# Edge features of the first message stage: computed in the send stage and stored, instead of in the message stage

### What is the reference?

```python
# L0: agg = segment_max(x[dst], src)
# L1, per edge:
h_src = node_features[src]
h_dst = node_features[dst]
msg_in = jnp.concatenate([h_src, h_dst, edge_features], axis=-1)    # 128 + 128 + 50
h = jax.nn.silu(msg_in @ msg_W1 + msg_b1)                           # 256 wide
messages = h @ msg_W2 + msg_b2
aggregated = jax.ops.segment_sum(messages, dst, num_segments=node_features.shape[0])
```

### What was edited?

The edge features' product with its weights, bias included, moves from edge1 to send. Send transposes the records it has loaded anyway, multiplies them with the weights (psE, psF), and ScalarE evicts the result and stores it to a new DRAM tensor `feats` (2 KB per edge pair of a partition and turn of edge1, 512 KB per turn of send). Edge1 loads it back, 256 KB per turn, in place of the 50 KB of records, and VectorE makes two additions where it made one: psH to the features, then that to the gathered rows. To make room in PSUM, send's psK and psX become single buffers, and the last 32 columns of its marks are summed after the loop (restp, restc) and no longer in a fourth bank.

```diff
 def send_phase(nc, S, a):
...
-        psK = [ph.bank(f"psK{k}") for k in range(2)]
-        psX = [ph.bank(f"psX{k}") for k in range(2)]
+        we = ph.sb("we", [P, H])
...
+        eT = ph.sbs("eT", 2, [P, 2, P])
+        fe = ph.sbs("fe", NF, [P, 2, 2, H])
+        psK, psX, psE = (ph.bank(n) for n in ("psK", "psX", "psE"))
+        psF = ph.ctx.enter_context(nc.psum_tensor("send_psF", [P, 2, 2 * H], F32))
...
+            for i in range(NM // KM):
+                wait(v, s_used, i - 1)
+                m = slice(i * KM, (i + 1) * KM)
+                v.tensor_tensor(restp[i % 2][:], S.iota[:].rearrange("p (k n) -> p k n", k=1).to_broadcast([P, KM, P]),
+                                over(S.mark_p[:, m], KM, P), ALU.is_equal)
...
+                if s == 0:
+                    act.wait_ge(s_F[b], r + 1)
+                    wait(act, s_kept[b % NF], (r * (DEEP // NF) + b // NF) * 16)
+                    act.activation(fe[b % NF][:], psF[:, :, :].rearrange("p k (q c) -> p q k c", q=2),
+                                   ACT.Copy).then_inc(s_f[b], 1)
...
+                elif s == 2:
+                    act.wait_ge(s_f[b], r + 1)
+                    act.dma_start(S.feats[bass.ds(g * 2, 2), :, :].rearrange("g p c -> p g c"),
+                                  fe[b % NF][:].rearrange("p q k c -> p q (k c)")).then_inc(s_kept[b % NF], 16)
+                else:
+                    o, n = two_before(b, r, DEEP)
+                    act.wait_ge(s_T[b], r + 1)
+                    wait(act, s_F[o], n)
+                    act.activation(eT[b % 2][:].rearrange("p q e -> p (q e)"), psE[:, 0:2 * P], ACT.Identity,
+                                   scale=own[:, 0:1], bias=own[:, 1:2]).then_inc(s_eT[b], 1)
+            runs(GT, [1, 1, 1, 0], DEEP, act, step)
...
+                elif s == 1:
+                    pe.wait_ge(s_eT[b], r + 1)
+                    wait(pe, s_f[o], n)
+                    for q in range(2):
+                        for k in range(2):
+                            c = slice(EP * k, EP * (k + 1))
+                            last = pe.matmul(psF[:, k, q * H:(q + 1) * H], eT[b % 2][c, q, :], we[c, :], start=True, stop=True)
+                    last.then_inc(s_F[b], 1)
+                elif s == 4:
+                    pe.wait_ge(s_rec[b], (r + 1) * 16)
+                    wait(pe, s_eT[o], n)
+                    for q in range(2):
+                        last = pe.transpose(psE[:, q * P:(q + 1) * P],
+                                            pl[b][:].rearrange("p k c -> p (k c)")[:, 2 * q * PC:2 * q * PC + P], S.ident[:])
+                    last.then_inc(s_T[b], 1)
...
-            runs(GT, [7, 8, 8], DEEP, pe, step)
+            runs(GT, [7, 8, 8, 8, 7], DEEP, pe, step)
...
 def edge1_phase(nc, S, a, agg):
...
+        ff = ph.sbs("ff", NB, [P, G2, H])
...
-                wait(sp, s_T[o], n)
-                sp.dma_start(pl[b % NB][:, :, 0:NE], rec[:, bass.ds(g * G2, G2), 0:NE]).then_inc(s_rec[b], 16)
+                wait(sp, s_in[o], n)
+                sp.dma_start(ff[b % NB][:].rearrange("p k c -> p (k c)"),
+                             S.feats[bass.ds(g, 1), :, :].rearrange("a p c -> p (a c)")).then_inc(s_ff[b], 16)
...
+                elif s == 4:
+                    v.wait_ge(s_H[b], r + 1)
+                    v.wait_ge(s_ff[b], (r + 1) * 16)
+                    v.tensor_tensor(ff[b % NB][:], psH[b % 2][:, :, 0:H], ff[b % NB][:], ALU.add).then_inc(s_part[b], 1)
                 else:
-                    v.wait_ge(s_H[b], r + 1)
+                    v.wait_ge(s_part[b], r + 1)
                     v.wait_ge(s_got[b], (r + 1) * 16 * G2)
-                    rows = fs[b % NB][:]
-                    v.tensor_tensor(rows, psH[b % 2][:, :, 0:H], rows, ALU.add).then_inc(s_in[b], 1)
-            runs(GT, [0, LAG, LAG, LAG, 2], DEEP, v, step)
+                    v.tensor_tensor(fs[b % NB][:], ff[b % NB][:], fs[b % NB][:], ALU.add).then_inc(s_in[b], 1)
+            runs(GT, [0, LAG, LAG, LAG, 2, 2], DEEP, v, step)
...
-                    act.activation(ohT[b % 2][:], psT[b % 2][:, 0:G2 * P], ACT.Copy)
-                    act.activation(eT[b % 2][:], psT[b % 2][:].bitcast(F32)[:, P:2 * P], ACT.Copy).then_inc(s_TT[b], 1)
+                    act.activation(ohT[b % 2][:], psT[b % 2][:, 0:G2 * P], ACT.Copy).then_inc(s_TT[b], 1)
...
-                    wait(pe, s_in[o], n)
+                    wait(pe, s_part[o], n)
...
-                    for k in range(G2):
-                        c = slice(EP * k, EP * (k + 1))
-                        last = pe.matmul(psH[b % 2][:, k, 0:H], eT[b % 2][c, :], we[c, k, :], start=False, stop=True)
...
-                    last = pe.transpose(psT[b % 2][:].bitcast(F32)[:, P:2 * P], pl[b % NB][:].rearrange("p k c -> p (k c)"), S.ident[:])
...
+        S.feats = dram("feats", (NT // 2, P, 4 * D))
```

More of the change, by code:

```diff
@@ L583, in send_phase @@
     with Phase(nc, "send") as ph:
-        DEEP, G, MQ = 8, 4, 4
-        MW = TE // MQ
+        DEEP, G, MQ, MW, NM, KM = 8, 4, 3, 512, NT // 16, 8
+        MAIN = MQ * MW
+        REST = TE - MAIN
+        H, NE, EP, NF = 2 * D, 50, 64, 4
         pl = ph.sbs("pl", DEEP, [P, G, PC])
@@ L592, in send_phase @@
         hotp = ph.sbs("hotp", 2, [P, P], BF16)
-        hotc = ph.sbs("hotc", 2, [P, TE], BF16)
+        hotc = ph.sbs("hotc", 2, [P, MAIN], BF16)
+        restp = ph.sbs("restp", 2, [P, KM, P], BF16)
+        restc = ph.sbs("restc", 2, [P, KM, REST], BF16)
         lane = ph.sb("lane", [P, 1])
@@ L598, in send_phase @@
         degb = ph.sb("degb", [P, P])
-        psK = [ph.bank(f"psK{k}") for k in range(2)]
-        psX = [ph.bank(f"psX{k}") for k in range(2)]
+        we = ph.sb("we", [P, H])
+        half = ph.sb("half", [P, 2])
+        own = ph.sb("own", [P, 2])
+        eT = ph.sbs("eT", 2, [P, 2, P])
+        fe = ph.sbs("fe", NF, [P, 2, 2, H])
+        psK, psX, psE = (ph.bank(n) for n in ("psK", "psX", "psE"))
+        psF = ph.ctx.enter_context(nc.psum_tensor("send_psF", [P, 2, 2 * H], F32))
+        s_w, s_wz, s_own = ph.sem("s_w"), ph.sem("s_wz"), ph.sem("s_own")
+        s_restv, s_used = ph.sem("s_restv"), ph.sem("s_used")
+        s_T, s_eT, s_F, s_f = (ph.sems(n, DEEP) for n in ("s_T", "s_eT", "s_F", "s_f"))
+        s_kept = ph.sems("s_kept", NF)
         s_rec, s_key, s_K, s_ohT = (ph.sems(n, DEEP) for n in ("s_rec", "s_key", "s_K", "s_ohT"))
@@ L614, in _ @@
         def _(sp):
+            sp.wait_ge(s_wz, 1)
+            for k in range(2):
+                sp.dma_start(we[PC * k:PC * k + NE, :], a.L1_gnn_msg_W1[2 * D:2 * D + NE, :]).then_inc(s_w, 16)
+                sp.dma_start(we[PC * k + NE:PC * k + NE + 1, :], a.L1_gnn_msg_b1.rearrange("(a d) -> a d", a=1)).then_inc(s_w, 16)
             def step(s, g, b, r):
+                wait(sp, s_T[b], r)
                 wait(sp, s_sent[b], r * 16 * G)
@@ L630, in _ @@
             pool.memset(zb[:], 0.0).then_inc(s_lane, 1)
+            pool.memset(we[:], 0.0).then_inc(s_wz, 1)
             def step(s, g, b, r):
@@ L647, in _ @@
             v.wait_ge(s_lane, 2)
+            v.tensor_scalar(half[:, 0:1], lane[:], float(EP), float(-PC), ALU.is_ge, ALU.mult).then_inc(s_own, 1)
+            v.wait_ge(s_own, 1)
+            v.tensor_tensor(half[:, 1:2], lane[:], half[:, 0:1], ALU.add).then_inc(s_own, 1)
+            v.wait_ge(s_own, 2)
+            v.tensor_scalar(own[:, 0:1], half[:, 1:2], float(NE), None, ALU.is_lt).then_inc(s_own, 1)
+            v.tensor_scalar(own[:, 1:2], half[:, 1:2], float(NE), None, ALU.is_equal).then_inc(s_own, 1)
             v.tensor_tensor(hotb[:], S.iota[:, 0:NBLK].rearrange("p (k n) -> p k n", k=1).to_broadcast([P, NJ, NBLK]),
@@ L665, in step @@
                     v.tensor_scalar(hotp[h][:], S.iota_b[:], S.mark_p[:, m], None, ALU.is_equal)
-                    v.tensor_scalar(hotc[h][:], col[:], S.mark_c[:, m], None, ALU.is_equal).then_inc(s_hot[h], 1)
+                    v.tensor_scalar(hotc[h][:], col[:, 0:MAIN], S.mark_c[:, m], None, ALU.is_equal).then_inc(s_hot[h], 1)
                 elif s == 3:
@@ L674, in step @@
                     wait(v, s_heard, g - 1)
-                    v.tensor_scalar(ohT[b % 2][:].rearrange("p k e -> p (k e)"), psK[b % 2][:, :], lane[:], None,
+                    v.tensor_scalar(ohT[b % 2][:].rearrange("p k e -> p (k e)"), psK[:, :], lane[:], None,
                                     ALU.is_equal).then_inc(s_ohT[b], 1)
             runs(GT, [0, 1, 0, 2], DEEP, v, step)
+            for i in range(NM // KM):
[3 more added lines that the diff above has]
+                                over(S.mark_p[:, m], KM, P), ALU.is_equal)
+                v.tensor_tensor(restc[i % 2][:], col[:, MAIN:].rearrange("p (k n) -> p k n", k=1).to_broadcast([P, KM, REST]),
+                                over(S.mark_c[:, m], KM, REST), ALU.is_equal).then_inc(s_restv, 1)
@@ L679, in _ @@
         @block.scalar
         def _(act):
+            act.wait_ge(s_own, 4)
             def step(s, g, b, r):
```

(80 more changed lines are left out.)

### What does the profiler show before the change?

How to read it: one execution, slowest core, us unless ns; L and a number is a source line. 1 busy time by engine, 2 the same in 40 slices (tenths; PEclk the granted TensorE clock), 3 DMA queues, 4 the chain that set the end, 5 groups by cost and what they waited for, 6 DMA issues and landing times. The chain is left out here.

```text
span 13222.5 us, 229631 instructions
## 1 busy us (share of the span) xinstructions
PE 9062.6 (69%) x51429; PEld 6811.3 (52%) x51626; DVE 7779.7 (59%) x18397; ACT 4272.6 (32%) x14053; POOL 8516.9 (64%) x9167
## 2 busy tenths in 40 slices
PE   8666666555555589799999998777777775444444
PEld 7555555444344478655555555545545474333333
DVE  9877777444334467566565554477777734333334
ACT  0322222111111156455555554455555432000002
POOL 0677777777777744566666663377777704777775
PEclk9877777655555599899999999999899966555555
DMA  5333333222222289566666665222222311222224
GB/s 198 47 50 49 49 49 49 59 75 74 74 74 73 69 277 321 165 186 185 184 185 184 184 184 128 51 56 56 56 56 56 54 24 54 52 52 52 52 52 58
DMA packets 2004069, 1307.26 MB, mean 99 GB/s; under 512 B 1477267, under 2 KB 1755599, under 8 KB 2003970
## 3 DMA queue, kind: packets, MB, share of 16 engines
q1 hardware_dynamic: 1679682, 604.85, 19.7%
q0 software_dynamic: 324288, 701.18, 19.0%
HBM read 939.12 MB, written 372.83 MB: 99 GB/s over the span
## 5 line engine op out<-in xcount | busy, mean ns | idle before, releaser
L1114 POOL DMA_INDIRECT edge_fs<-tab_a,edge_ix x1664 | 1615.8, 971 | 1076.7 <-ACT edge_ix L1235 564.0
L2090 POOL DMA_INDIRECT edge_ys<-tab,edge_ix x1664 | 1583.2, 951 | 905.6 <-issue 507.0
L461 POOL DMA_INDIRECT records<-place_pl,place_place x1568 | 1609.1, 1026 | 838.1 <-issue 477.2
L638 POOL DMA_INDIRECT by_src<-send_row,send_pl x1664 | 1683.8, 1012 | 516.2 <-issue 507.1
L1636 POOL DMA_INDIRECT edge_sv<-tab,edge_ix x1664 | 1613.2, 969 | 550.4 <-issue 420.8
L2134 PE MATMUL edge_psA<-edge_ys,edge_oh 128*128 128x128 f32 x3328 | 861.4, 440 | 1262.6 <-DMA edge_ys<-tab,edge_ix 1245.0
L2134 PEld LDWEIGHTS edge_psA<-edge_ys,edge_oh 128*128 128x128 f32 x3328 | 741.1, 328 | 1383.0 <-issue 1199.9
L1751 PE MATMUL edge_psA<-edge_oh,edge_m 128*128 128x128 f32 x6656 | 952.0, 302 | 566.1 <-DVE edge_m L1732 565.6
L1751 PEld LDWEIGHTS edge_psA<-edge_oh,edge_m 128*128 128x128 f32 x6656 | 868.7, 211 | 635.0 <-DVE agg L1691 613.1
L1262 PE MATMUL edge_psH<-edge_fd,edge_ohT 128*128 128x256 f32 x3328 | 923.6, 400 | 191.4 <-issue 108.5
L731 PE MATMUL send_psX<-x_res,send_ohT 128*128 x3328 | 802.5, 417 | 294.8 <-DVE send_ohT L675 176.2
(11 more groups left out here) (356 smaller groups left out, 22374.7 us busy)
## 6 DMA issues: line engine op xcount, KB each, us to landing
edge_fd<-tab_b SPq DMA_DIRECT2D x1664, 128.0 KB
max_row<-by_src SPq DMA_DIRECT2D x392, 256.0 KB, 4.2
running<-max_back POOLq DMA_DIRECT2D x392, 256.0 KB
records<-count_tmpl SPq DMA_DIRECT2D x64, 858.0 KB, 20.2
send_pl<-records SPq DMA_DIRECT2D x416, 132.0 KB, 2.4
edge_pl<-records SPq DMA_DIRECT2D x832, 50.0 KB
place_pl<-in_edge_attr SPq DMA_DIRECT2D x390, 100.0 KB
by_src<-send_row,send_pl POOLq DMA_INDIRECT x1664, 2.3
```

The source lines that it names most:

```text
L461: pool.indirect_dma_start(S.records[:], bass.IndirectOffsetOnAxis(ap=place[b][:, k:k + 1], axis=0), pl[b][:, k, :], None, bounds_check=bou ...
L638: pool.indirect_dma_start(S.by_src[:], bass.IndirectOffsetOnAxis(ap=at, axis=0), row[b][:, k, :], None, bounds_check=bound, oob_is_err=Fal ...
L1114: pool.indirect_dma_start(rows[b % len(rows)][:, k, :], None, table[:], bass.IndirectOffsetOnAxis(ap=ix[b][:, k:k + 1], axis=0)).then_inc( ...
L2090: pool.indirect_dma_start(ys[b][:, k, :], None, table, bass.IndirectOffsetOnAxis(ap=ix[b][:, k:k + 1], axis=0)).then_inc(s_got[b], 16)
```

### How long did it take before?

| | us |
|---|---|
| time, median of 3 runs (lowest to highest) | 13217.96 (13217.54 to 13225.31) |
| the profiled execution: its own time | 13224.11 |
| span of its profile | 13222.5 |
| TensorE matmul busy | 9062.6 (69%) |
| VectorE busy | 7779.7 (59%) |
| ScalarE busy | 4272.6 (32%) |
| GpSimd busy | 8516.9 (64%) |
| mean granted TensorE clock | 0.787 of full |

### What was predicted before the run?

The prediction took VectorE to bound edge1 at 2.85 us per pair and GpSimd's scatters to bound send. It summed 13,218 - 230 (edge1) + 15 (send's start and end) to about 13,000 us, range 12,870 to 13,150.

### Did it help?

Slower: a run takes 0.88% more time than it did.

The changed kernel takes 13332.47 us (median of 4 runs, 13319.38 to 13340.13) against 13217.75 us (13207.16 to 13225.31): 1.0088 times as long, 95% interval 1.0073 to 1.0102, 115 us slower. The profiled execution has a span of 13317.8 us, 95.3 us above that of before.

The account below looks back on a forecast made before the run.

Parts of the forecast that it names:

- the path through edge1: Edge1: TensorE sets the 3.125 us pair before the change, VectorE about 2.85 us after it, gaining about 230 us.
- TensorE sets the period: Edge1 before: TensorE, busy 466.48 of 500 us at full clock, paces the 3.125 us per pair of tiles.
- TensorE falls to about 2.2 us per pair: Edge1: removing the edge-feature matmuls (0.70 us per pair), a transpose and an eviction leaves TensorE about 2.2 us.
- Then VectorE sets the pace, at 2.85 us per pair: Edge1 after: VectorE's 2.64 us of work plus some 0.2 us of waits and register loads bound each pair.
- The price of the second add: Edge1: VectorE's second 512-wide add was estimated at 0.69 us per pair, the same as the psH add.
- 768 KB per pair take 2.75 us of DMA: Edge1: at 184 GB/s for a share of 0.66, a pair's bytes take 2.75 us, just under VectorE's 2.85.
- Send hides the new work behind the scatters: Send: about 2 us of added TensorE work at full clock, 4 at half, and the stores hide behind GpSimd's 5.25 us.
- 15 us for start and end of the stage: Send: start and end of the stage were expected to cost perhaps 15 us, added to the forecast time.
- The other side that I named: Send: clock stays near half, a turn takes 6.8 us, costing 620 us, kernel near 13,600 us; slower had chance 0.12.
- The gain that was forecast: Edge1: (3.125 - 2.85) x 832, about 230 us; a faster kernel was given chance 0.82.

### Why was the prediction wrong?

I forecast 13,000 us, a gain; it became 13332.47 us, a loss of 115 us. The step that failed is the path through edge1: the forecast took TensorE, and then VectorE, for what paces the stage, and put the time that a DMA takes to land at nothing as long as the bytes fit. The main cause of the loss is a loop through SyncE, the engine that issues the loads of edge1, which the forecast did not look at: with two buffers for the destination rows (fd), SyncE may issue the next rows only after the psH product of two pairs before, it then has 2.3 us of serial work, and the rows must land before the next product can start. The features that edge1 now loads, 256 KB per pair in place of 50 KB, make those rows land later, on average 3.21 us after the second of the pair's two loads is issued, in place of 2.31. That is more than the 0.61 us by which the psH product became shorter, so two pairs take 6.6 us in place of 6.3, and SyncE's wait for psH grows from 16.6 to 52.7 us in 500 us. Two runs show it: reading the block numbers before that wait, nothing else changed, took the changed kernel to 13083.38 us, and loading only 64 KB of the features brought the landing to 2.78 us and the kernel to 13167.88 us.

- *"TensorE sets the period" of edge1 before, at 2.9 us busy of 3.125.* Too simple, and the step that failed first. TensorE was nearly full, but SyncE's turn, some 3.0 us of issues and number reads, was as long, and the loop already made it wait at times: the kernel before gained 85 us when both block numbers were read ahead of the wait, with TensorE's work as it was. The profile's busy shares leave out DMA-issuing instructions, and I read "not listed" as "free". The Trainium skill (Perfetto Trace Analysis, What "DMA-bound" means) names an issuing engine whose track is solid with DMA slices as one of the ways to be DMA-bound. The trace agrees in part: SyncE is full here, but its track is not solid, for the three issues take only 0.99 us of a turn of 2.86 us and the two number reads between them 1.68 us.
- *TensorE falls to about 2.2 us per pair.* Right: 2.19 us. It shortened the loop by the 0.61 us of the psH product, and the later rows took more than that back: TensorE stood idle before the psH product for 162.9 us of 500, and each product starts 0.09 us (median) after its rows have landed.
- *Then VectorE sets the pace, at 2.85 us per pair.* The price of the second add was right (0.693 us measured for 0.69), its role was not. Cutting the add to one column gave 56 us in the changed kernel, and nothing (13087.45 against 13083.38 us) once the block numbers were read early. The 56 us came with rows that landed 0.14 us earlier, for a reason that was not isolated. VectorE set the pace in neither kernel.
- *768 KB per pair take 2.75 us of DMA, "just under".* This asked only whether the bytes fit into the period. (With a KB of 1,024 bytes the sum gives 2.82 us, which is still under the 2.85.) They did fit: at 2.99 us per pair DMA ran at 263 GB/s and a share of 0.85. Their cost came as later landing, 2.31 to 3.21 us, inside a loop that holds only two pairs. Bytes were the right suspect and throughput the wrong measure.
- *Send hides the new work behind the scatters, as the busier TensorE gets more clock.* Right. The granted clock rose from 0.57 to 0.81, TensorE's 355.81 us in 96 turns are 3.7 us of a turn of 5.2, and the scatter sets the turn as before. I added 15 us for start and end of the stage; from its first to its last scatter send became 21.1 us shorter. The scatter's mean fell from 1012 to 1000 ns, 20.6 us of busy time over its 1,664 calls; why it did was not tested.
- *The other side that I named, a clock that stays low in send, 13,600 us,* did not happen. The loss came from a stage in which I had only looked for the size of the gain.

The gain that was forecast exists only in part: with the block numbers read early in both kernels, the changed one is at 0.9902 and the unchanged one at 0.9936 of the kernel before, so the change is then worth some 45 us, give or take 30. What keeps the pair at 2.99 us in that version is, by the trace, SyncE's own turn: less its waits of 7.5 us in 500 it is at work for 2.94 us per pair, 2.86 us in most turns and more in some. No run shortened that turn with all else left in place, so this is argued and not shown.

### What carries over to other kernels?

Before moving work off the busiest engine, list for the same stage the turn of every engine that issues DMAs: issues, register reads and waits in program order; it may be full although no busy share shows it. A load that is added "because the bytes fit" is to be held against each loop that has a landing in it, divided by the number of its buffers. And work that an in-order queue does behind a wait, but does not need the wait for, belongs ahead of it: here moving two reads was worth 249 us in the changed kernel, where the rows land late, and 85 us in the kernel before.

### What did the runs show of the hardware that was not expected?

Moving the feature load to another engine's queue, so that two queues carried what one had carried, made the kernel slower, by 171 us: the products waited 2.46 and 2.33 us at a time for the fd rows, and SyncE waited 153.8 us of 500. The rows of a pair landed 3.58 us after the second of their two issues, and 3.21 us with one queue. The Trainium skill (DMA: Bandwidth & Descriptors, Issuing engines are not separate DMA queues) says that DMAs from different engines run on the same 16 DMA engines and interleave, and that issuing from several engines saves only sequencer time. The run agrees that there is no bandwidth to win (225 GB/s in edge1, 239 with one queue), and goes further: the saved issue time was smaller than what the later rows cost. That the interleaving itself delayed them fits, but was not isolated; the load also stood at another place of the order.

A load of the same 128 KB landed later long before the DMA engines were full: 2.31 us after its issue in the kernel before, at a DMA share of 0.66, and 3.21 us in the changed kernel, at 0.80, while 0.85 was reached once the block numbers were read early. The share alone does not tell the landing: with a quarter of the features loaded it took 2.78 us at a share of 0.67.

In send, the mean granted clock of TensorE went from 0.57, near its lower level of 1.2 GHz, to 0.81 when its busy time went from 263.79 to 355.81 us in 500. The scatter, which sets the turn there, did not slow down beside 218 MB of stores: 1000 ns each, 1012 before.
